# Two attentions moved ahead of an output product, and new orders of work at the start and on three engines

## The diff under test

- On TensorE, attentions 6 and 7 run ahead of output product 5, and `BANK_TURNS` is made to fit.
- ScalarE splits k's first weights (`weight_hi("k", 0)`) ahead of x's second chunk.
- Dummies run only between the products of q's first chunk, not between those of k's.
- VectorE, ScalarE, GpSimd and SP get new orders of the same steps.

```diff
--- before.py
+++ after.py
@@ -219,9 +219,9 @@
 
 
         BANK_TURNS = [
-            [("q", 0), ("k", 4), ("q", 6), ("v", 1), ("v", 3), ("a", 1), ("o", 3), ("v", 7), ("a", 3), ("o", 8)],
-            [("q", 1), ("k", 5), ("k", 6), ("k", 7), ("a", 0), ("a", 1), ("o", 2), ("a", 2), ("a", 3)],
-            [("q", 2), ("q", 4), ("q", 7), ("a", 0), ("o", 1), ("v", 5), ("a", 2), ("o", 5), ("o", 7)],
+            [("q", 0), ("k", 4), ("q", 6), ("v", 1), ("v", 3), ("a", 1), ("o", 3), ("v", 7), ("o", 5)],
+            [("q", 1), ("k", 5), ("k", 6), ("k", 7), ("a", 0), ("a", 1), ("o", 2), ("a", 2), ("a", 3), ("o", 7)],
+            [("q", 2), ("q", 4), ("q", 7), ("a", 0), ("o", 1), ("v", 5), ("a", 2), ("a", 3), ("o", 8)],
             [("q", 3), ("q", 5), ("v", 0), ("v", 2), ("o", 0), ("v", 4), ("v", 6), ("o", 4), ("o", 6)]]
 
         def banks_of(job):
@@ -323,9 +323,9 @@
             transpose_across(4)
             store(0)
             transpose_across(5)
-            store(1)
             transpose_across(6)
             transpose_across(7)
+            store(1)
             store(2)
             store(3)
             store(4)
@@ -380,13 +380,13 @@
             pool.wait_ge(consts_ready, 3)
             shift(0)
             shift(1)
+            divide(0)
+            divide(1)
+            shift(2)
             add_output_bias(0)
-            divide(0)
+            shift(3)
             add_output_bias(1)
-            shift(2)
             add_output_bias(2)
-            divide(1)
-            shift(3)
             divide(2)
             add_output_bias(3)
             add_output_bias(4)
@@ -396,25 +396,25 @@
             shift(5)
             add_output_bias(6)
             add_output_bias(7)
+            divide(4)
             negate_mean(0)
+            negate_mean(1)
             inverse_deviation(0)
-            negate_mean(1)
-            divide(4)
-            inverse_deviation(1)
             shift(6)
             divide(5)
-            negate_mean(2)
             shift(7)
             divide(6)
+            negate_mean(2)
+            inverse_deviation(1)
+            divide(7)
             inverse_deviation(2)
             negate_mean(3)
+            negate_mean(4)
             inverse_deviation(3)
-            divide(7)
-            negate_mean(4)
             inverse_deviation(4)
             negate_mean(5)
+            inverse_deviation(5)
             negate_mean(6)
-            inverse_deviation(5)
             inverse_deviation(6)
 
         @block.scalar
@@ -504,72 +504,72 @@
             for i, cols in enumerate(in_parts("q", 0)):
                 act.dma_start(staged["q"][:, 0, cols], Wq[0:P, cols]).then_inc(w_part_in("q", 0, i), 16)
             split_hi_first_chunk()
+            weight_hi("k", 0)
             split_hi(0, 1)
-            weight_hi("k", 0)
+            split_hi(0, 2)
             weight_hi("k", 1)
-            split_hi(0, 2)
+            weight_hi("k", 2)
             split_hi(0, 3)
-            weight_hi("k", 2)
             split_hi(1, 0)
-            weight_hi("k", 3)
             split_hi(1, 1)
             split_hi(1, 2)
-            split_hi(1, 3)
             weight_hi("v", 0)
             weight_hi("v", 1)
+            split_hi(1, 3)
+            weight_hi("k", 3)
+            q_to_sbuf(0)
+            q_to_sbuf(1)
+            q_to_sbuf(2)
+            weight_hi("o", 0)
             weight_hi("v", 2)
-            q_to_sbuf(0)
-            weight_hi("o", 0)
-            q_to_sbuf(1)
             weight_hi("v", 3)
             weight_hi("o", 1)
-            q_to_sbuf(2)
             q_to_sbuf(3)
+            k_to_sbuf(4)
             weight_hi("o", 2)
             weight_hi("o", 3)
-            k_to_sbuf(4)
             exponential(0)
+            k_to_sbuf(5)
+            exponential(1)
             q_to_sbuf(4)
-            exponential(1)
-            k_to_sbuf(5)
             q_to_sbuf(5)
-            copy_diagonal(0)
+            q_to_sbuf(6)
             k_to_sbuf(6)
             exponential(2)
-            q_to_sbuf(6)
+            copy_diagonal(0)
             exponential(3)
+            copy_diagonal(1)
             q_to_sbuf(7)
             k_to_sbuf(7)
-            copy_diagonal(1)
-            copy_diagonal(2)
             attention_hi(0)
             attention_hi(1)
             exponential(4)
+            copy_diagonal(2)
             exponential(5)
             copy_diagonal(3)
             sum_squares(0)
-            sum_squares(1)
             attention_hi(2)
             attention_hi(3)
+            normalise(0)
+            exponential(6)
+            sum_squares(1)
             copy_diagonal(4)
-            exponential(6)
-            normalise(0)
+            exponential(7)
+            copy_diagonal(5)
             sum_squares(2)
-            copy_diagonal(5)
-            exponential(7)
-            sum_squares(3)
             normalise(1)
+            copy_diagonal(6)
             attention_hi(4)
             attention_hi(5)
+            copy_diagonal(7)
             normalise(2)
-            copy_diagonal(6)
-            normalise(3)
-            copy_diagonal(7)
+            sum_squares(3)
             sum_squares(4)
             attention_hi(6)
+            normalise(3)
             attention_hi(7)
+            sum_squares(5)
             normalise(4)
-            sum_squares(5)
             bring_in_square_root()
             sum_squares(6)
             normalise(5)
@@ -696,92 +696,92 @@
                                         rstd[:, LAST:], ALU.subtract, ALU.mult).then_inc(last_normed, 1)
 
             weight_hi("q", 0)
+            weight_lo("q", 0)
             split_lo(0, 0)
-            weight_lo("q", 0)
             weight_lo("k", 0)
             split_lo(0, 1)
             weight_hi("q", 1)
+            weight_lo("q", 1)
             weight_hi("q", 2)
-            weight_lo("q", 1)
             weight_lo("k", 1)
+            weight_hi("q", 3)
+            weight_lo("q", 2)
             weight_lo("k", 2)
-            weight_hi("q", 3)
             split_lo(0, 2)
             split_lo(0, 3)
-            weight_lo("q", 2)
             weight_lo("q", 3)
-            split_lo(1, 0)
             weight_lo("v", 0)
-            split_lo(1, 1)
             transpose_biases()
             mark_missing_edges()
-            weight_lo("v", 1)
+            split_lo(1, 0)
+            split_lo(1, 1)
             weight_lo("k", 3)
             split_lo(1, 2)
-            weight_lo("v", 2)
+            weight_lo("v", 1)
+            split_lo(1, 3)
+            first_k_to_sbuf(0)
+            first_k_to_sbuf(1)
             weight_lo("o", 0)
-            first_k_to_sbuf(0)
-            split_lo(1, 3)
-            first_k_to_sbuf(1)
             first_k_to_sbuf(2)
             first_k_to_sbuf(3)
+            weight_lo("v", 2)
             weight_lo("o", 1)
             mask_scores(0)
             mask_scores(1)
             find_max(0)
+            find_max(1)
             weight_lo("o", 2)
-            find_max(1)
+            weight_lo("o", 3)
+            sum_rows(0)
+            mask_scores(2)
+            sum_rows(1)
             weight_lo("v", 3)
-            sum_rows(0)
-            weight_lo("o", 3)
-            sum_rows(1)
-            mask_scores(2)
             find_max(2)
-            transpose_blocks(0)
             mask_scores(3)
             find_max(3)
+            transpose_blocks(0)
             v_to_sbuf(0)
             sum_rows(2)
             transpose_blocks(1)
+            sum_rows(3)
             transpose_blocks(2)
-            sum_rows(3)
             v_to_sbuf(1)
             mask_scores(4)
             mask_scores(5)
             find_max(4)
+            v_to_sbuf(2)
             find_max(5)
-            v_to_sbuf(2)
-            transpose_blocks(3)
             attention_lo(0)
             attention_lo(1)
+            transpose_blocks(3)
+            v_to_sbuf(3)
             mask_scores(6)
+            sum_rows(4)
             mask_scores(7)
             add_residual(0)
-            v_to_sbuf(3)
-            sum_rows(4)
+            find_max(6)
             add_residual(1)
-            find_max(6)
             sum_rows(5)
+            attention_lo(2)
+            find_max(7)
+            attention_lo(3)
             transpose_blocks(4)
-            attention_lo(2)
-            attention_lo(3)
-            find_max(7)
             v_to_sbuf(4)
+            sum_rows(6)
             transpose_blocks(5)
             add_residual(2)
-            sum_rows(6)
-            add_residual(3)
             v_to_sbuf(5)
             sum_rows(7)
+            transpose_blocks(6)
+            add_residual(3)
+            transpose_blocks(7)
             v_to_sbuf(6)
-            transpose_blocks(6)
-            transpose_blocks(7)
             attention_lo(4)
             attention_lo(5)
+            v_to_sbuf(7)
             add_residual(4)
-            v_to_sbuf(7)
+            add_residual(5)
             attention_lo(6)
-            add_residual(5)
```

(12 more changed lines are left out.)

## The computation

```python
q = heads(x @ Wq + bq)
k = heads(x @ Wk + bk)
v = heads(x @ Wv + bv)
scores = einsum('bhqd,bhkd->bhqk', q, k) * scale
scores = where(adj[:, None] == 0, -inf, scores)
attn = softmax(scores)
out = einsum('bhqk,bhkd->bhqd', attn, v)
x = layernorm(x + out.reshape(b, s, 512) @ Wo + bo)
```

## Where the time went without the edit

| | before |
|---|---|
| time, median of 3 | 121.28 us (121.22 to 126.11) |
| the profiled execution's own time | 121.06 us |
| its span on the slowest core | 119.2 us (all cores 116.8 to 119.2) |
| PE busy | 110.1 us (92%) |
| DVE busy | 76.8 us (64%) |
| ACT busy | 64.8 us (54%) |
| POOL busy | 49.8 us (42%) |
| granted TensorE clock of this core | 0.995 |
| chain that ended last, by engine | PE 58%, DMA 13%, POOL 11%, ACT 6%, issue 4%, DVE 3%, SPq 2% |

### Its profile

The page is one execution under the profiler, slowest core; times in us unless marked ns, Lnnn a source line. Parts: engine busy times, 40 slices in busy tenths (PEclk is TensorE's granted clock), DMA queues, the critical chain, the costliest instruction groups (busy, mean ns, idle before and its releaser), DMA issues.

```text
span 119.2 us, 3410 instructions; the slowest of 8 cores (116.8 to 119.2 us)
## 1 busy us (share of the span) xinstructions
PE 110.1 (92%) x1458; PEld 87.1 (73%) x1458; DVE 76.8 (64%) x113; ACT 64.8 (54%) x107; POOL 49.8 (42%) x59
## 2 busy tenths in 40 slices
PE   7996999999999999999899999999999999797920
PEld 5753588888887888888587788878888787675920
DVE  0322849293938979529558998899967594705461
ACT  4205234828720076007859089825675879946961
POOL 1000000000000680399999969448946955030340
PEclk9999999999999999999999999999999999999998
DMA  2899998991000057971103013200115005350125
GB/s 75 176 215 298 294 279 293 271 247 61 0 0 5 5 93 138 371 276 50 47 19 74 0 30 92 67 0 5 47 46 160 19 5 154 91 203 13 75 88 176
DMA packets 9183, 13.60 MB, mean 114 GB/s; under 512 B 1360, under 2 KB 3920, under 8 KB 9168
## 3 DMA queue, kind: packets, MB, share of 16 engines
q1 hardware_dynamic: 8736, 12.99, 38.8%
q10 hardware_dynamic: 432, 0.39, 1.0%
HBM read 9.18 MB, written 2.10 MB: 95 GB/s over the span
## 4 chain that ended last, share of the span: by engine, by line
PE 58%; DMA 13%; POOL 11%; ACT 6%; issue 4%; DVE 3%; SPq 2%; POOLq 0%; DVEq 0%; ACTq 0%
PE ps_r L798 8%; PE ps_r L799 7%; PE ps_r L800 7%; DMA x_raw<-in_xT 7%; DMA resid<-in_x 6%; PE ps_s L880 5%; PE ps_r L920 5%; POOL x_raw L349 5%; PE ps_r L916 4%; PE ps_r L917 4%; PE ps_r L899 4%; PE ps_s L814 3%; PE ps_s L819 2%; PE ps_s L824 2%; ACT w_stage L464 2%
## 5 line engine op out<-in xcount | busy, mean ns | idle before, releaser
L342 POOL TENSOR_TENSOR x_raw<-x_raw,row_max 128x1024 f32<-128x1024 f32 x8 | 15.9, 1998 | 40.1 <-DVE row_max L639 40.1
L464 ACT COPY w_stage<-w_stage 32x512 f32<-32x512 f32 x32 | 19.7, 616 | 12.9 <-DVE w_stage L655 9.0
L349 POOL TENSOR_TENSOR x_raw<-x_raw,row_inv 128x1024 f32<-128x1024 f32 x8 | 15.2, 1904 | 0.0
L655 DVE STREAM_TRANSPOSE w_stage<-x_raw 128x1024 f32<-128x1024 f32 x8 | 9.8, 1228 | 8.0 <-POOL x_raw L349 8.0
L916 PE MATMUL ps_r<-wo_hi,oT_hi 128*128 128x512 f32 (+1 forms) x36 | 13.1, 371 | 0.8 <-ACT oT_hi L471 0.8
L454 ACT ACTIVATE x_raw<-x_raw 128x1024 f32<-128x1024 f32 x8 | 8.4, 1057 | 9.0 <-POOL x_raw L342 8.9
L917 PE MATMUL ps_r<-wo_lo,oT_hi 128*128 128x512 f32 (+1 forms) x36 | 12.9, 366 | 0.0
L798 PE MATMUL ps_r<-wv_hi,x_hi 128*128 128x512 f32 x32 | 12.9, 404 | 0.0
L799 PE MATMUL ps_r<-wv_lo,x_hi 128*128 128x512 f32 x32 | 12.5, 390 | 0.0
L800 PE MATMUL ps_r<-wv_hi,x_lo 128*128 128x512 f32 x32 | 12.5, 390 | 0.0
L358 POOL TENSOR_TENSOR resid<-resid,bo_rows 128x512 f32<-128x512 f32 x8 | 10.2, 1286 | 5.4 <-DMA resid<-in_x 5.4
(11 more groups left out here) (86 smaller groups left out, 225.5 us busy)
## 6 DMA issues: line engine op xcount, KB each, us to landing
resid<-in_x SPq DMA_DIRECT2D x4, 512.0 KB, 9.0
w_stage<-w_stage SPq DMA_DIRECT2D x32, 64.0 KB, 2.0
x_raw<-in_xT SPq DMA_DIRECT2D x7, 256.0 KB, 8.5
out<-resid SPq DMA_DIRECT2D x7, 256.0 KB, 2.0
w_stage<-in_Wk SPq DMA_DIRECT2D x4, 256.0 KB, 8.5
w_stage<-in_Wv SPq DMA_DIRECT2D x4, 256.0 KB, 6.9
x_raw<-in_Wo SPq DMA_DIRECT2D x4, 256.0 KB, 5.6
w_stage<-in_Wq SPq DMA_DIRECT2D x3, 256.0 KB, 8.8
```

What stands on the lines that cost most here:

```text
L342: nc.gpsimd.tensor_tensor(scores[p % SB], scores[p % SB], row_max[:, p % SB, :].unsqueeze(2).to_broadcast([P, HEADS, NODES]), ALU.subtract ...
L349: nc.gpsimd.tensor_tensor(scores[p % SB], scores[p % SB], row_inv[:, p % SB, :].unsqueeze(2).to_broadcast([P, HEADS, NODES]), ALU.mult).th ...
L464: nc.scalar.copy(probsT[p % 2][quadrant(b, h), h], blocksT[p % 2][quadrant(b, h), h]).then_inc(diag_copied, 1)
L655: nc.vector.transpose(blocksT[p % 2], scores[p % SB].rearrange("p j (h k) -> p h j k", h=2)).then_inc(blocksT_ready, 1)
```

## Measured

Run time went down by 3.3%.

| | before | after |
|---|---|---|
| time, median | 121.07 us (6 runs) | 116.75 us (6 runs, 116.45 to 118.03) |
| ratio to before, 95% interval | | 0.9668 [0.9628, 0.9707] |
| span of the profiled execution, slowest core | 119.2 us | 114.9 us |
| spans of all cores | 116.8 to 119.2 us | 113.5 to 114.9 us |

The account below looks back on a forecast made before the run. TensorE was taken to bound the kernel, busy 110.1 of 119.2 us. Gains of 2.0 us at the start and 1.4 us at the end made 3.4 us; 2.9 us was kept, giving 118.4 us, range 117.0 to 120.9 us.

Parts of the forecast that it names:

- About 1.1 us less: At the start, TensorE's 1.15 us wait for k's first split weights goes once ScalarE makes them earlier: about 1.1 us less.
- About 0.9 us less: Two dummy groups of 0.43 us each between k's first products on TensorE go: about 0.9 us less.
- The 2.0 us of the start: The gain from k's first weights and the dummies, 2.0 us, should last to the end, q's next products following without wait.
- Output product 5 now fills the first: At the end, output product 5 fills TensorE's 0.8 us wait for the high half of attention 6.
- if attention 7's probabilities are ready about 3 us earlier: Condition for the 1.4 us gain at the end; earlier divisions on GpSimd were said to make it likely, not sure.
- In VectorE's new order the low half no longer stands behind a transpose: At the end, TensorE's 0.7 us wait for the low half of attention 4 goes through VectorE's new order.
- New waits will take some of it: New orders on four engines turn some of the 3.4 us sum into new waits, so 2.9 us is kept.
- The rival, the clock held by the dummies: Without dummies, 24 matmuls at half rate cost 5.4 us, ending at about 123.3 us; slower by over 2%: chance 0.07.

## Looking back

### Why the prediction was right or wrong

The prediction was 118.4 us (117.0 to 120.9), faster by over 2% as the likeliest case; measured were 116.75 us, just below the range, or 117.3 us by the ratio (0.9668 of the 121.28 us known then), inside it. The direction held, and the gain was larger than the 2.9 us forecast: 4.0 to 4.3 us. That the number came this near is in part luck: one term of the sum, TensorE's new order at the end, brought next to nothing, one was there only on some cores, and gains that the sum did not have made up for them.

**What made the kernel faster.** TensorE sets the time, and the change took away four stretches in which it stood or computed nothing, and a little of the tail behind it. The largest single share that every core had is that of the dummies (small products of zeros between k's first products); the others together are larger:
- The two dummies cost 1.15 us (the stretch from k's first product to q's second chunk went from 4.00 to 2.85 us on every core). Taken out of the old kernel alone they brought the time from 121.11 to 119.76 us (ratio 0.9884 [0.9818, 0.9951]); put back into the new one, they cost 1.0 us.
- A wait of TensorE at k's product 7, for a bank that ScalarE empties late. Its cause is GpSimd's list, in which an addition that waits for the residual's load stood ahead of the division of pair 0. Moving the division ahead, alone, brought the time from 122.44 to 119.84 us (ratio 0.9861 [0.9788, 0.9935], 1.7 us by the ratio). The wait differed from core to core (the stretch around it 28.06 to 29.64 us before, 27.94 to 28.15 us after, and 29.02 to 27.99 us from slowest core to slowest), and the time is that of the slowest core.
- The new lists at the end: the low half of attention 4 stands on VectorE behind the transposition of pair 7, which no longer waits for pair 7's division. 0.94 us of TensorE's last stretch (from attention 4 to its last product), measured with TensorE's old order in place.
- k's first weights split ahead of x's second chunk: the stretch from q's first product to k's first was up to 6.03 us over the cores and is now at most 4.79 us. It was not run alone; the share, 0.3 us in the median and 1.2 us from slowest core to slowest, is read from the traces.
- The tail behind TensorE, 0.3 us: on ScalarE the normalisation of pair 6, behind which the square root of the last pair stands, ends earlier against the variance (the root starts 0.10 us after the variance is there, 0.37 us before). This was read from the traces, not run alone.

**"About 1.1 us less" for k's first split weights: the wait went, but most executions had less to win.** On the slowest core of the two profiles the stretch fell by 1.24 us (5.71 to 4.47 us). Four of the eight cores had at most 0.12 us to win there (4.47 to 4.59 us before, against 4.47 us). In three more profiles of kernels with the split in its old place the slowest core took 5.11, 4.46 and 4.46 us for it, so that it had 0.6 us or nothing to win. The forecast took the wait of one core in one execution for that of the kernel.

**"About 0.9 us less" for the dummies: right in kind, sized too low.** It took only the time for which the dummies were shown, 2 x 0.43 us. Measured were 1.15 us, since the products on both sides of a dummy lose their overlap too.

**The 2.0 us of the start "should carry through to the end": right.** With the dummies out alone the time fell by 1.35 us, and back in the new kernel they cost 1.0 us. With the three early edits on the old lists (dummies out, k's weights first, division first) the time was 118.51 us, 2.4% less than before. There is one reservation: in the profile of that kernel TensorE waits 1.7 us on the slowest core for the low part of k's last chunk, which VectorE's new list makes sooner. That execution took 119.53 us, the three others 118.41 to 118.53 us, so they had less of it or none.

**"Output product 5 now fills the first" wait, 0.8 us less: the step that failed.** It does fill the wait for the high half of attention 6, but the swap moves attention 7 ahead by an output product, and its blocks are not there: a new wait of 0.5 us on the slowest core, 0.17 to 0.65 us on five others and none on two. With the swap undone the new kernel took 116.83 us, against 116.75; with the swap alone the old one took 122.11 us, against 121.11 (ratio 1.0073 [1.0028, 1.0117]). The swap is worth nothing that can be measured in the time. The prediction named a condition, "if attention 7's probabilities are ready about 3 us earlier", and took the divisions for what would decide it. With the swap alone they do decide it. In the new kernel the condition is met, and more: pair 7's blocks are transposed 0.8 us after attention 4 starts, where it was 6.3 us before. What binds there is the issue of the DMAs, in the chain of waits of the new kernel:

```profile
93.11 0.51 SPq L271
93.67 0.58 SPq L271
94.30 1.53 SPq L271
95.86 0.59 SPq L271
96.57 0.52 SPq L271
97.09 0.42 issue
97.51 0.51 SPq L271
98.07 0.58 SPq L271
98.70 2.00 DMA w_stage<-w_stage
100.75 0.86 PE ps_r L897 x53
```

SP can begin to move pair 6's blocks only when attention 4 has freed their buffer, at 93.1 us; pair 7's are transposed by 92.9 us. It issues eight transfers for pairs 6 and 7 one after the other until 99.3 us, and the last lands 2.0 us after its issue began, so attention 7 starts at 100.75 us, however early the divisions are. The Trainium skill, "DMA: Bandwidth & Descriptors", section "Anatomy of one DMA — SWDGE (gpsimd) path", puts the fixed part of a DMA issued through GpSimd at about 2.0 us, most of it the receipt that the last byte was written. These 64 KB transfers, issued by SP, show the same 2.0 us.

**"In VectorE's new order the low half no longer stands behind a transpose", 0.7 us less: the wait went, for another reason, and it was worth more.** The wait went with the swap undone too, and TensorE's last stretch fell by 0.94 us with it. But in both lists of VectorE the low half of attention 4 comes after the transposition of pair 7. What changed is when that transposition runs. The rows of the kernel before, on its slowest core:

```profile
98.10 1.91 POOL L349 TENSOR_TENSOR x_raw<-x_raw,row_inv 128x1024 f32<-128x1024 f32 x1
100.14 1.25 DVE L655 STREAM_TRANSPOSE w_stage<-x_raw 128x1024 f32<-128x1024 f32 x1 [1.77 <-POOL x_raw L349]
...
100.74 0.39 PE L916 MATMUL ps_r<-wo_hi,oT_hi 128*128 128x512 f32 x1
100.97 0.39 PE L917 MATMUL ps_r<-wo_lo,oT_hi 128*128 128x512 f32 x1
...
101.31 1.25 DVE L661 TENSOR_TENSOR oT_lo<-ps_r,oT_hi 128x512 fp32r<-128x512 f32 x2
102.02 0.73 PE L920 MATMUL ps_r<-wo_hi,oT_lo 128*128 128x512 f32 x2 [0.66 <-DVE oT_lo L661]
```

And of the new kernel:

```profile
91.69 1.25 DVE L655 STREAM_TRANSPOSE w_stage<-x_raw 128x1024 f32<-128x1024 f32 x1 [0.43 <-POOL x_raw L349]
...
96.80 1.29 DVE L661 TENSOR_TENSOR oT_lo<-ps_r,oT_hi 128x512 fp32r<-128x512 f32 x2 [3.29 <-ACT oT_hi L471]
```

Before, the transposition waits 1.77 us for the division of pair 7 on GpSimd, whose list has pair 3's deviation ahead of it; the low half, ready to be made, waits behind both. After, the transposition is done at 92.9 us, and the low half waits for nothing but the high half. This is read from the traces: which of the new lists brings it was not run alone.

The same rows show why a wait costs more than its idle time. Matmuls shown as 0.39 us long start 0.23 us apart (100.74, 100.97). Over the wait they start 1.05 us apart (100.97, 102.02), 0.82 us more, where 0.66 us are shown as idle; the next one starts late by another 0.11 us.

**"New waits will take some of it": wrong in sign.** The prediction took 0.5 us off its sum of 3.4 us for this. The new orders removed more waits than they made: it overlooked that the wait for the bank of k's product 6 hung on one misplaced addition. The list of waits shows it with 0.5 us on the slowest core (1.1 us on another), and the stretch around it fell by 1.03 us. The tail had 0.3 us to give. Against this stood 0.6 us by which the first product of the slowest core started later in the new kernel's profile (6.22 us, 5.61 us before), ahead of everything that the change touches.

**The rival, the clock held by the dummies: fell.** With the dummies out alone, the granted clock from 4.0 to 15.3 us was 1.00, the level of 2.4 GHz, on all cores. The Trainium skill, "TensorE: Matmul & The Clock Gate", section "Part 1: The HAM clock gate", says that the default state is throttled and activity releases it. By that rule the clock should stay up where products run without a pause, and the trace agrees: k's products follow those of q at once.

### What to carry to other kernels

Engines that work through fixed lists pass waits on through steps that have nothing to do with each other: before taking a short wait on the busiest engine as given, follow it up through each list to the first step that waits for a load, and ask whether that step must stand there. Look at that wait on all cores and in more than one execution: here it was nothing on four cores and 0.3 to 1.1 us on the others. Price a wait, or a filler, by how far apart the products around it start, not by the idle or busy time shown. A new order on the busiest engine need not be worth anything by itself, as here: run it with the other engines' lists undone and the lists with it undone, to see which of the two earned the time.

### What the runs showed of the hardware

A group of two small matmuls (160 columns) between streams of 512-column matmuls costs 0.57 us, where the row shows 0.43 us. A wait between 512-column matmuls that is shown as 0.66 us of idle time costs 0.93 us. Issuing one 64 KB transfer within SBUF takes SP 0.51 to 0.59 us (1.53 us once), and the last of eight landed 2.0 us after its issue began. The landing of the first loads differs by more than 1 us between the cores of one execution (TensorE's first product starts at 4.73 to 6.19 us before, 4.83 to 6.22 us after), and this decides in part which core is the slowest.
